# Filling the query and key stacks of a decoder layer straight from SBUF in place of a trip through DRAM scratch

**Trace summary.** One profiled execution on the slowest core, in us unless ns is written; L12 is line 12 of the kernel. 1 busy time (PEld: TensorE's weight loads), 2 busy tenths in 40 slices (PEclk: granted clock), 3 DMA queues, 4 the chain that ended last, 5 costly groups with the idle time before them and its releaser, 6 DMA issues.

```text
span 1105.3 us, 33918 instructions
## 1 busy us (share of the span) xinstructions
PE 874.3 (79%) x13841; PEld 612.6 (55%) x13967; DVE 681.8 (62%) x1540; ACT 421.8 (38%) x600; POOL 194.1 (18%) x176
## 2 busy tenths in 40 slices
PE   2375788888888888888888888988888887987564
PEld 1243456656555655656655655656555565655443
DVE  6635557666665757666675756666665666665433
ACT  1031434534343444423443444534343442533322
POOL 4401111212021211211121211212021111211101
PEclk9987889989998989979998999989898998999857
DMA  1515353534344353523444353533344353441300
GB/s 39 100 28 118 78 120 79 120 73 88 76 99 89 78 127 77 126 57 65 95 104 89 77 127 77 107 78 85 67 101 97 77 127 74 92 91 34 79 12 10
DMA packets 81316, 92.18 MB, mean 83 GB/s; under 512 B 14943, under 2 KB 75058, under 8 KB 76654
## 3 DMA queue, kind: packets, MB, share of 16 engines
q1 hardware_dynamic: 81262, 91.39, 38.4%
HBM read 53.08 MB, written 37.17 MB: 82 GB/s over the span
## 4 chain that ended last, share of the span: by engine, by line
PE 37%; DMA 26%; issue 12%; SPq 9%; ACT 7%; DVE 4%; POOL 4%; POOLq 0%; ACTq 0%; DVEq 0%
DMA q_stack<-q_scr 11%; DMA cq_stack<-cq_scr 9%; SPq L332 4%; PE score L975 4%; DMA q_scr<-q_parts 4%; PE score L1047 4%; PE sums L999 4%; PE score L971 4%; PE sums L1006 3%; PE score L986 3%; PE score L1063 2%; SPq L324 2%; PE score L1059 2%; ACT probs L539 2%; POOL cq_parts L455 2%
## 5 line engine op out<-in xcount | busy, mean ns | idle before, releaser
L548 ACT ACTIVATE cprobs<-score 77x1024 f32<-77x1024 f32 x128 | 129.6, 1013 | 237.4 <-PE score L1082 235.1
L539 ACT ACTIVATE probs<-score 128x1024 f32<-128x1024 f32 x128 | 129.4, 1023 | 137.9 <-PE score L1063 137.9
L813 DVE TENSOR_REDUCE cneg_max<-score 128x8 f32<-128x616 f32 x128 | 102.4, 800 | 79.5 <-PE score L1047 77.6
L798 DVE TENSOR_REDUCE neg_max<-score 128x8 f32<-128x1024 f32 x64 | 78.2, 1225 | 99.7 <-PE score L975 99.2
L1047 PE MATMUL score<-ck_stack,cq_stack 99*128 99x77 bf16 x1024 | 60.8, 205 | 46.3 <-DMA cq_stack<-cq_scr 34.5
L971 PE MATMUL score<-band,pick_hi 128*128 128x512 bf16 x111 | 49.6, 528 | 59.7 <-DMA q_stack<-q_scr 58.1
L1047 PEld LDWEIGHTS score<-ck_stack,cq_stack 99*128 99x128 bf16 x1024 | 47.0, 101 | 79.1 <-issue 37.4
L999 PE MATMUL sums<-cprobs,cv_heads 128*32 128x128 f32 x2048 | 83.0, 280 | 8.4 <-ACT cprobs L548 8.4
L447 POOL TENSOR_TENSOR rstd<-var_eps,neg_half 128x4 f32<-128x4 f32 x48 | 48.5, 1011 | 213.5 <-DVE var_eps L743 206.1
L1082 PE MATMUL score<-cq_stack,ck_stack 128*77 128x256 bf16 x512 | 78.3, 282 | 7.5 <-DMA cq_stack<-cmax_mid 7.4
L999 PE MATMUL sums<-probs,v_heads 128*32 128x128 f32 x2048 | 84.2, 283 | 0.0
(11 more groups left out here) (143 smaller groups left out, 1467.8 us busy)
## 6 DMA issues: line engine op xcount, KB each, us to landing
k_stack<-k_scr SPq DMA_DIRECT2D x32, 384.0 KB, 6.0
ck_stack<-ck_scr SPq DMA_DIRECT2D x32, 231.0 KB, 4.2
k_scr<-k_parts SPq DMA_DIRECT2D x32, 192.0 KB, 2.8
q_scr<-q_parts SPq DMA_DIRECT2D x32, 192.0 KB, 2.9
q_stack<-q_scr SPq DMA_DIRECT2D x32, 192.0 KB
cq_scr<-cq_parts SPq DMA_DIRECT2D x32, 192.0 KB, 2.8
cq_stack<-cq_scr SPq DMA_DIRECT2D x32, 192.0 KB
x_in<-in_x_dram SPq DMA_DIRECT2D x16, 256.0 KB, 3.0
```

The source lines that it names most:

```text
L539: nc.scalar.activation(probs[:, k % 3].rearrange("p g a q -> p (g a q)"), score[ST_SLOT[k]][:, :], ACT.Exp).then_inc(exp_done, 1)
L548: nc.scalar.activation(cprobs[0:TC, k % 2].rearrange("p g a q -> p (g a q)"), score[k % 2][0:TC, :], ACT.Exp).then_inc(cexp_done, 1)
L813: nc.vector.tensor_reduce(cneg_max[:, a, :, b].rearrange("p (n i) -> p n i", n=2), src, AX_X, ALU.max, negate=True).then_inc(cmax_taken, 1)
```

**Starting point.**

- measured, median of three: 1108.43 us
- profiled execution: 1107.04 us, span 1105.3 us
- TensorE busy: 874.3 us, 79%
- VectorE busy: 681.8 us, 62%
- ScalarE busy: 421.8 us, 38%
- GpSimd busy: 194.1 us, 18%
- DMA queue q1: 81262 packets, 91.39 MB, 38.4% of 16 engines
- shares of the chain that ended last: PE 37%, DMA 26%, issue 12%, SyncE's DMA issue 9%, ACT 7%
- in it: q_stack from q_scr 11%, cq_stack from cq_scr 9%, q_scr from q_parts 4%
- a 64 KB store of k_parts, issue to landing: 2.5 us, median

**Reference program.**

```python
q = split_heads(x @ Wq); k = split_heads(x @ Wk); v = split_heads(x @ Wv)
scores = jnp.einsum('bhld,bhlwd->bhlw', q, k_win) * scale       # window of 64
attn = jax.nn.softmax(jnp.where(invalid, -jnp.inf, scores), axis=-1)
x = x + merge(attn @ v_win) @ Wo                                # self, on layernorm(x)

q = split_heads(query @ Wq.T + bq) * SCALE
k = split_heads(ctx @ Wk.T + bk); v = split_heads(ctx @ Wv.T + bv)
scores = jnp.einsum('bhqd,bhsd->bhqs', q, k) + mask * -100.0
x = x + merge(softmax(scores) @ v) @ Wo.T + bo                  # cross, on layernorm(x)

x = x + sigmoid(xr @ W_r.T) * (relu(xk @ W_k.T) ** 2 @ W_v.T)   # feed-forward, on layernorm(x)
```

**Patch.** The four scratch tensors of queries and keys are gone, with their stores and the semaphores of these. A stack is filled by twelve transfers from the parts, one for each half and each of the six blocks: from 64 partitions with 512 tokens (308 for cross keys), 1 KB (616 bytes) each, to eight partitions with eight heads each. The key and the query fill stand one behind the other in SyncE's order; for the cross side the wait for the low parts moves from the end of a step to the head of the next. The parts may be overwritten when the stack is complete.

```diff
-            def store_parts(parts, scr, stored):
+            def stack_queries(parts, dst, stacked):
                 for a in range(2):
-                    sp.dma_start(scr[a].rearrange("p d g t -> (d g) p t"),
-                                 parts[HALF * a:HALF * a + HALF]).then_inc(stored, 16)
-
-            def stack_queries(scr, dst, stacked):
-                rows = dst.rearrange("p a g b q -> p a (g b q)")
-                for a in range(2):
-                    for c, n in ((0, 3), (3, 2), (5, 1)):
+                    for c, part in enumerate(QPART):
                         r = 48 * a + DH * c
-                        sp.dma_start(rows[r:r + DH * n, a, :],
-                                     scr[a, 0:n].rearrange("p d g t -> (p d) (g t)")).then_inc(stacked, 16)
-
-            def store_key_rows(parts, scr, stored):
-
+                        sp.dma_start(dst[r:r + DH, a].rearrange("p g b q -> p g (b q)"),
+                                     parts[HALF * a:HALF * a + HALF, part, :]).then_inc(stacked, 16)
+
+            def stack_keys(parts, dst, stacked):
                 for a in range(2):
                     for c, part in enumerate(KPART):
-                        if part == 0 and c or part == 1 and KPART[c - 1] == 1:
-                            continue
-                        n = KPART.count(part)
-                        sp.dma_start(scr[a, c:c + n].rearrange("c d g t -> (d g) c t"),
-                                     parts[HALF * a:HALF * a + HALF, part:part + 1, :]
-                                     .to_broadcast([HALF, n, parts.shape[2]])).then_inc(stored, 16)
-
-            def stack_keys(scr, dst, stacked):
-                rows = dst.rearrange("p g b k -> p (g b k)")
-                for a in range(2):
-                    sp.dma_start(rows[48 * a:48 * a + 48, :],
-                                 scr[a].rearrange("c d g t -> (c d) (g t)")).then_inc(stacked, 16)
+                        r = 48 * a + DH * c
+                        sp.dma_start(dst[r:r + DH].rearrange("p g b k -> p g (b k)"),
+                                     parts[HALF * a:HALF * a + HALF, part, :]).then_inc(stacked, 16)
...
-                    sp.wait_ge(ck_stored, 96 * u + 96)
-                    stack_keys(ck_scr, ck_stack[:, :, :, :], ck_stacked)
-                    sp.wait_ge(cq_stored, 32 * u + 32)
-                    stack_queries(cq_scr, cq_stack[:, :, :, :, :], cq_stacked)
+                    sp.wait_ge(ck_lo, u + 1)
+                    stack_keys(ck_parts, ck_stack, ck_stacked)
+                    sp.wait_ge(cq_lo, u + 1)
+                    stack_queries(cq_parts, cq_stack, cq_stacked)
...
-                if head:
-                    sp.wait_ge(k_lo, n + 1)
-                    store_key_rows(k_parts[:, :, :], k_scr, k_stored)
...
                 if head:
-                    sp.wait_ge(q_lo, n + 1)
-                    store_parts(q_parts[:, :, :], q_scr, q_stored)
+                    sp.wait_ge(k_lo, n + 1)
                     if body:
                         sp.wait_ge(sT_made, 8 * s + 8)
                     else:
                         sp.wait_ge(zeros_made, 2)
-                    sp.wait_ge(k_stored, 96 * n + 96)
-                    stack_keys(k_scr, k_stack[:, :, :, :], k_stacked)
-                    sp.wait_ge(q_stored, 32 * n + 32)
-                    stack_queries(q_scr, q_stack[:, :, :, :, :], q_stacked)
-                if body:
-                    sp.wait_ge(ck_lo, s + 1)
-                    store_key_rows(ck_parts[:, :, :], ck_scr, ck_stored)
+                    stack_keys(k_parts, k_stack, k_stacked)
+                    sp.wait_ge(q_lo, n + 1)
+                    stack_queries(q_parts, q_stack, q_stacked)
...
-                if body:
-                    sp.wait_ge(cq_lo, s + 1)
-                    store_parts(cq_parts[:, :, :], cq_scr, cq_stored)
```

**Predicted.** Bound: TensorE waiting on both stack fills, set by SyncE's issues at 0.655 us. Landings 3.9 us (self) and 5.3 us (cross) later, 9.2 us over 15 rounds, 138 us: 1246, less a little for hidden work: 1240 us, range 1135 to 1285.

**After the run.** New time over old: 1.313, so slower.

The kernel after takes 1456.7 us (median of ten, 1448.11 to 1461.36), the kernel before 1109.19 us: a ratio of 1.313, 95% interval 1.309 to 1.317. The forecast of 1240 us had the sign right and stopped at less than half of the loss.

A forecast was written before the change was run, and what follows sets the result against it.

The forecast's parts named there:

- the price of an issue: SyncE's 24 issues per stack pair: 0.655 us each, as in stores of 64 partitions in 1 KB pieces.
- the two stack fills set the round: Self and cross side: TensorE stands behind each fill's last load, so moving these two landings moves each of about 15 rounds.
- the landing of the last transfer: End of each fill: last issue plus 2.5 us for 64 KB, 3.9 us later (self) and 5.3 us later (cross).
- The rival of a kernel near 1045 us: Issues into SBUF at 0.35 us: transfers start 2 to 3 us earlier, 4.5 us a round; chance of faster 0.14.
- the forecast's sum of 1246 us: Both fills together 9.2 us later a round, 15 rounds, 138 us more: 1246 us, before taking a little off.
- what a delayed round hides: Whole round: a delayed round hides some work, so a little came off 1246 us, giving 1240 us.
- a pure issue bound (1246): Both fills: 24 issues at 0.655 us plus 2.5 us of landing, without the deduction for hidden work: 1246 us.

**Why the prediction was wrong.**

The forecast was 1240 us with a range to 1285; measured were 1456.7 us against 1109.2 before. The direction was right, and so was the price of an issue, but one term was mis-sized, and it is about half of the loss.

**Right: the two stack fills set the round.** TensorE waits for the last query transfer of a fill, in the self-attention and in the cross-attention. Call a fill the time from the moment SyncE is free for it to the landing of that transfer. In the mean of all rounds the two fills grew from 14.1 us each to 24.6 and 23.7, and the round from 62.1 to 84.5 us. Fifteen rounds make 336 of the 344 us between the two profiled spans, and 302 of these lie in the fills.

**Right: the price of an issue.** It was taken as 0.655 us, from stores of the same 64 partitions in 1 KB pieces, and not as the 0.35 us of the old loads. Measured: 12 issues in 7.77 us, 0.65 each. With the trip through DRAM scratch and its 8 KB rows kept, but the loads cut into twelve transfers a stack, an issue took 0.36 us; with the same loads in 1 KB pieces it took 0.69 us. All of these write SBUF, so the small pieces cost it and not the target. The rival of a kernel near 1045 us, which hoped for 0.35 us because the target lies in SBUF, is out.

**Wrong: the landing of the last transfer.** The forecast took the 2.5 us of a 64 KB store and added it to the last issue, as if each transfer were done before the next ones came. In the steady rounds the last transfer took 10.78 us on the self side and 7.34 on the cross side, 8.3 and 4.8 us more. In the first five rounds it took 3.0 to 8.3 us on the self side. Added up over fifteen rounds, the landings took 165 us more than 2.5 us each; with the forecast's sum of 1246 us that makes 1411. The other 46 us up to 1456.7 are not split up by this sum; a part of them is the rest of the round, told below under what a delayed round hides.

**Main cause of the measured outcome.** A fill is 24 transfers of 64 pieces of 1 KB (616 bytes for cross keys), each into eight adjacent partitions. Two costs come of that. First, the transfers settle at 66 GB/s, less than SyncE's 101 GB/s, so they pile up. When the eight target partitions of each transfer were put six apart, with the issues unchanged, the last transfer landed after 2.3 us, the rate was 103 GB/s and the kernel took 1278.7 us: 178 us of the 347 us lost were this. Second, the issues: in that kernel, still 172 us above the one before measured beside it, each fill ends 2.3 us after its 24th issue, with fills of 17.6 and 19.0 us where the forecast had 17.6 and 19.4. With two parts per transfer, so half of the issues, and sixteen target partitions three apart, the kernel took 978.2 us, 0.884 of the kernel before. That kernel shows what issues and rate are worth, but it is no kernel for this layer: two parts that belong on different partitions land side by side in one row, which also makes its pieces 2 KB. With 1 KB pieces, as the layer needs, half of the issues was not tried. Leaving DRAM was not the loss: with the trip through DRAM kept, but its loads cut into twelve transfers a stack of the same 1 KB pieces into eight adjacent partitions, the kernel took 1512.6 us. The loss is the shape of the transfers.

The Trainium skill bears on the first cost: "SBUF — State Buffer", section "Door 1: The DMA port swizzle", says that four neighbouring partitions share one of sixteen DMA ports and that a port gives about 27 GB/s. As an estimate by that page, eight adjacent partitions reach two ports and get 54 GB/s, while eight that lie six apart reach six to eight. The traces agree in direction: 66 against 103 GB/s with eight partitions, 125 against 194 with sixteen. They do not agree in size: 66, 82 and 107 GB/s went into blocks of eight adjacent partitions, by source and length of piece, and 121 for some us of an early round; there the measurement decides. Several transfers, each to another block, can be in flight at once, and the estimate is for one.

**Small: what a delayed round hides.** A few us were taken off for hidden work. None shows as hidden: the part of a round outside the two fills grew, from 33.9 to 36.2 us in the mean, 34 us over fifteen rounds. After the long wait of a steady round TensorE's granted clock was 0.50 (the 1.2 GHz level) and 0.74 in the mean of the first score's 6 us, against 1.00 in a round from the middle of the kernel before (there, too, it was 0.63 and 0.72 in two earlier rounds). With the targets six apart this part was 36.4 us, 37 us more over fifteen rounds, and it is most of where a pure issue bound (1246) misses the 1278.7 us of that kernel.

**What stays open.** That adjacency and 1 KB pieces together make the steady rate low is shown; by which part of the path they do is not. Nor is it shown why the first five rounds were spared a part of it. In each of them some issues took longer (twelve in 8.2 to 9.5 us, in place of 7.8 to 7.9), and the rate behind them was higher, 121 GB/s in one; a gap between issues may set the transfers free of one another, but no run changed the gaps alone. A transfer with eight target partitions showed a DMA share of 0.57 when it was slow, one with sixteen 1.08, which fits half of the engines taking part. The Trainium skill, "DMA: Bandwidth & Descriptors", section "Rules for kernel authors", says that an outermost dimension under sixteen confines a transfer to at most that many engines. But eight partitions carried 103 GB/s when spread, so that was not what held them to 66. Whether the source in SBUF costs the step from 82 GB/s (1 KB pieces loaded from DRAM scratch) to 66 by itself wasn't tried: the kernel with scratch also has store traffic.

**What to carry to other kernels.**

A trip through DRAM that is replaced by many small transfers must be priced twice: issues times their cost on the one queue that issues them, and bytes over the rate that this shape of transfer reaches; the later of the two ends sets the wait. The landing time of a transfer of another shape, 2.5 us here, did not carry over to the last of 24 in a row, 10.8 us; look for a window in which the rate stays flat below what is issued. If the order of partitions is free, as in a sum over partitions with both operands permuted alike, step the target partitions apart: here that was worth 178 us, with the same sums. Moving twice as much per issue took 300 us more, but in a kernel that does not compute the layer and with longer pieces; whether a right kernel can have that is open.

**What the runs showed of the hardware.**

- The rate of a row of SBUF to SBUF transfers depended on which partitions they wrote: with 1 KB pieces, a steady 66 GB/s into eight adjacent ones and 103 into eight six apart, which is all that was issued; with 2 KB pieces, 125 GB/s into sixteen adjacent and 194 into sixteen three apart.
- The same transfers into eight adjacent partitions ran at 121 GB/s in a window of an early round, behind issues that came late, and at 66 in the rounds with evenly spaced issues.
- The busy share of the DMA engines is no measure of bytes: 0.57 at 66 GB/s and 0.38 at 103 GB/s in two kernels that move the same bytes in the same pieces.
- The cost of an issue went with its pieces: 0.69 us for 64 of 1 KB and 0.36 us for eight rows of 8 KB, both from scratch; 0.65 us for 64 pieces within SBUF, and 0.63 for 64 pieces of 2 KB.
